# Two masked-attention layers on one core: roots per group on POOL, small vectors loaded as rows, a turned first step, and the copy of sums behind the first widening

## The chip, the cores and the metric

The kernel runs on one core of a Trainium2 chip. Its engines are TensorE (PE), VectorE (DVE), ScalarE (ACT), GpSimd (POOL) and SyncE (SP, used for DMA issues). The metric is device time in microseconds. Three runs of the kernel before took 452.68 (median), 451.41 and 452.87 us.

## The reference, cut to what matters

```python
# x (4096,128) f32; adj (4096,4096) int32, symmetric, about 0.8% ones, ones on the diagonal
H = x @ W_fc + b_fc                                   # layer 1
s = (H @ w_att[:128])[:, None] + (H @ w_att[128:])[None, :] + b_att
x = layernorm(x + softmax(where(adj > 0, s, -1e9), 1) @ H)
h = x @ W                                             # layer 2
e = (h @ a[:128])[:, None] + (h @ a[128:])[None, :]
e = where(e > 0, e, 0.01 * e)
x = layernorm(x + elu(softmax(where(adj > 0, e, -1e12), 1) @ h))
```

Layer 1's scores are a sum of a row term and a column term, so the row term falls out of the softmax: the kernel multiplies the 0/1 masks with exp(column term) times the features. Layer 2's leaky score needs a weight for each pair.

## The kernel before, in words

P = 128 rows make a tile, there are 32 tiles, four make a group (8 groups). The work has three stages.

**Preparation.** SP loads W of layer 1 and x in four parts; ACT loads W of layer 2. The attention vectors, the bias column and b_att are loaded as columns, one 4-byte element to a partition: `a_cols`, `b_col`, `b_att_sb`. On TensorE, 12 products of zeros (`WARM`, L1077) come first, then both W are transposed, multiplied with the vectors into `wa_ps` (L1086 to L1088) and copied into `wcat` by VectorE (`first_weights`, L637). A loop over 8 parts p follows: `turn_x` and `make_h` on TensorE, `turn_out`, `exp_logits` and `first_part` on ACT, `weigh` on VectorE, `last_part` on POOL. At p = 1 VectorE also runs `second_weights` (L652); from p = 2 to 5 it converts the first four adjacency tiles, which TensorE turns one place later. ACT copies the first turned masks (`store_masks(0)`) at p = 6. Behind the loop TensorE makes two small products from `second_weights`, and VectorE takes them in `take_weights` in step 1.

**Share one of the adjacency (layer 1's aggregation).** 32 steps k, each of four tiles of 128 rows x 1024 columns of int32 (512 KB each, 128 loads by SP through 12 buffers; a buffer is loaded again when VectorE has converted its tile). Step k of a queue: VectorE converts the next tiles to bytes (`convert`, L634) between its widenings (`widen`, L697); TensorE turns them (`turn_masks`, L974) and aggregates step k - 1 (`aggregate`, L987, 16 products); ACT widens ring buffers 0 and 2 (L430) and copies the turned masks to the store (`store_masks`, L421). Every fourth step ends a group: ACT copies its sums (`take_sums`, L436) before the two widenings, TensorE multiplies them back (`rows_back`, L1002), VectorE finishes (`sums_in`, `statistics1`, `shifts1`), POOL takes roots (`root1`), ACT normalizes (`norm1`).

**Layer 2.** From the masks now stored in SBUF: for each tile j ACT computes excess weights (`excess`, L468), VectorE masks them (`mask_in`, L772), TensorE multiplies. First for the row groups 0 to 4 (`NB` = 5), the first share; then for groups 5 to 7, the second share (called share two here), with TensorE's L1042. During the second share groups 0 to 4 are finished: `project` on TensorE, `invert` on VectorE at j % 4 == 3, `elu_parts` on ACT at j = 4, 8, ..., 20, `finish` on VectorE at j = 5, 9, ..., 21. Then once, for all 20 tiles: `roots` on POOL (L356, L359), `shifts` on VectorE at j = 23 (L815), and `norm` on ACT (L494) at j = 27 to 31, one group each, with a write of out behind each. VectorE waits at j = 28 for a flag product that TensorE makes after tile 26. Groups 5 to 7 are finished behind the last tile, in halves.

All queues are written out by hand and run in program order. An engine waits on semaphores; whatever stands behind a wait in its queue waits too.

## Time and profile before

| | us |
|---|---|
| median of 3 runs | 452.68 |
| the profiled execution | 453.23 |
| its span (first to last instruction) | 451.5 |
| TensorE products busy | 415.9 (92%) |
| VectorE busy | 340.9 (76%) |
| ACT busy | 342.0 (76%) |
| POOL busy | 55.0 (12%) |

A row of a timeline gives start, duration, engine, line, operation, out<-in with shapes, the count of instructions merged, and in brackets how long the engine idled before and what ended that. In the chain of waits each piece was released by the piece before it. "Busy by stretch" gives for each engine how long it was busy in a window of time.

### The profile page before, as it was taken

The page shows a single profiled execution, that of the slowest core. Times are in us where ns is not written, and L with a number is a line of the kernel's source. Part 1 is how long each engine was busy: PE and PEld are TensorE (multiplying, and loading weights), DVE is VectorE, ACT ScalarE, POOL GpSimd, SP SyncE. Part 2 cuts the span into 40 slices and gives each one's busy share as a digit, 9 for nine tenths or more (in the row PEclk, how much of TensorE's full clock was granted, in tenths as well). Part 3 has the DMA queues.
Part 4 walks back from the last instruction along what each step waited for, and adds up shares of the span by engine and source line. Part 5 has one row for each costly group of instructions (what it writes and reads, how often), then busy time and mean ns, then how long its engine had stood idle before and what let it go on. Part 6 is the DMA issues. An engine that isn't in the chain of part 4 may idle for free.

```text
span 451.5 us, 5511 instructions
## 1 busy us (share of the span) xinstructions
PE 415.9 (92%) x1818; PEld 256.4 (57%) x1818; DVE 340.9 (76%) x611; ACT 342.0 (76%) x428; POOL 55.0 (12%) x75
## 2 busy tenths in 40 slices
PE   5869999999999998989989999999999999997991
PEld 3757787878787876865434444444444444442350
DVE  1798878979798987867966676676767777786856
ACT  1566788887888888679698778778787777768954
POOL 1360002112020202022200000000000000005013
PEclk9887999999999999899999999999999999999996
DMA  6999999999997997800000000000000000000211
GB/s 218 410 358 316 397 409 409 407 409 406 407 405 306 349 395 261 301 2 0 0 0 1 1 0 0 0 0 1 0 0 1 0 1 1 1 0 23 70 36 62
DMA packets 23952, 71.82 MB, mean 159 GB/s; under 512 B 3185, under 2 KB 7538, under 8 KB 23922
## 3 DMA queue, kind: packets, MB, share of 16 engines
q1 hardware_dynamic: 23200, 71.38, 41.2%
q8 instruction: 16, 0.26, 0.2%
q10 hardware_dynamic: 722, 0.07, 0.1%
q14 instruction: 14, 0.11, 0.1%
HBM read 69.34 MB, written 2.10 MB: 158 GB/s over the span
## 4 chain that ended last, share of the span: by engine, by line
PE 62%; DVE 19%; ACT 9%; issue 3%; DMA 3%; POOL 2%; ACTq 0%; POOLq 0%; DVEq 0%
PE banks L1029 26%; PE banks L987 24%; DVE deep_ring L772 6%; PE banks L974 5%; PE banks L1042 3%; DVE mask L634 2%; ACT ring L430 2%; ACT deep_ring L468 2%; DVE ring L772 2%; DMA b_att_sb<-in_L_gnn_b_att 2%; PE banks L961 1%; DMA adj_sb<-in_adj 1%; ACT y L519 1%; PE banks L1002 1%; ACT ring L522 1%
## 5 line engine op out<-in xcount | busy, mean ns | idle before, releaser
L987 PE MATMUL banks<-ring,feat 128*128 128x512 f32 x512 | 128.3, 403 | 6.2 <-ACT ring L430 6.2
L1029 PE MATMUL banks<-ring,feats_all 128*128 128x512 f32 x300 | 129.3, 592 | 1.2 <-DVE ring L772 1.2
L772 DVE SCALAR_TENSOR_TENSOR ring<-ring,store 128x1536 f32<-128x1536 f32 x65 | 94.2, 1491 | 39.3 <-ACT ring L468 39.2
L987 PEld LDWEIGHTS banks<-ring,feat 128*128 128x128 f32 x512 | 95.7, 192 | 26.8 <-issue 4.7
L468 ACT ACTIVATE ring<-grow_a,minus,fac 128x1536 f32<-128x1536 f32 x64 | 92.8, 1454 | 23.7 <-PE banks L1029 22.2
L1029 PEld LDWEIGHTS banks<-ring,feats_all 128*128 128x128 f32 x300 | 56.8, 190 | 72.8 <-issue 64.8
L1042 PE MATMUL banks<-deep_ring,feats_all 128*128 128x512 f32 x180 | 80.2, 597 | 4.5 <-DVE deep_ring L772 4.5
L421 ACT COPY store<-banks 128x2048 uint16<-128x2048 uint16 x31 | 57.8, 1865 | 20.0 <-PE banks L974 20.0
L430 ACT CAST ring<-store 128x1024 fp32r<-128x1024 uint8 x62 | 62.7, 1049 | 4.8 <-PE banks L987 2.6
L772 DVE SCALAR_TENSOR_TENSOR deep_ring<-deep_ring,store 128x1536 f32<-128x1536 f32 x30 | 51.3, 1744 | 13.1 <-ACT deep_ring L468 13.1
L697 DVE CAST ring<-store 128x1024 fp32r<-128x1024 uint8 x66 | 45.2, 689 | 19.0 <-ACT store L421 11.5
L1042 PEld LDWEIGHTS banks<-deep_ring,feats_all 128*128 128x128 f32 x180 | 33.1, 190 | 45.9 <-issue 35.5
L634 DVE TENSOR_SCALAR mask<-store 128x1024 uint8<-128x1024 int32 x72 | 48.5, 715 | 0.0
L468 ACT ACTIVATE deep_ring<-grow_b,minus,fac 128x1536 f32<-128x1536 f32 x30 | 47.9, 1692 | 0.0
L974 PE MATMUL banks<-ident,mask 128*128 128x128 bf16 x512 | 37.4, 223 | 8.1 <-DVE mask L634 8.1
L634 DVE TENSOR_SCALAR mask<-adj_sb 128x1024 uint8<-128x1024 int32 x56 | 38.8, 726 | 2.7 <-DMA adj_sb<-in_adj 2.5
L974 PEld LDWEIGHTS banks<-ident,mask 128*128 128x128 bf16 x512 | 30.1, 99 | 16.8 <-issue 8.7
L334 POOL TENSOR_TENSOR var<-mv,eps 128x4 f32<-128x4 f32 x8 | 5.4, 679 | 160.6 <-DVE mv L729 160.6
L356 POOL TENSOR_TENSOR var<-mv,eps 128x20 f32<-128x20 f32 x1 | 1.6, 1641 | 180.1 <-DVE mv L808 180.1
L519 ACT ACTIVATE y<-banks,linv 128x128 f32<-128x128 f32 x20 | 5.7, 368 | 14.8 <-DVE linv L794 14.8
L442 ACT ACTIVATE x_sb<-y,shift,rstd 128x128 f32<-128x128 f32 x32 | 13.2, 485 | 2.9 <-DVE shift L735 2.9
L463 ACT ACTIVATE feats_all<-x_sb,nlow,low 128x127 f32<-128x127 f32 x30 | 14.4, 480 | 0.0
(141 smaller groups left out, 297.8 us busy)
## 6 DMA issues: line engine op xcount, KB each, us to landing
store<-in_adj SPq DMA_DIRECT2D x72, 512.0 KB, 7.3
adj_sb<-in_adj SPq DMA_DIRECT2D x56, 512.0 KB, 7.0
x_sb<-in_x SPq DMA_DIRECT2D x4, 512.0 KB, 7.6
out_x<-y SPq DMA_DIRECT2D x5, 256.0 KB, 2.1
out_x<-y SPq DMA_DIRECT2D x6, 128.0 KB, 1.7
store<-in_L_gnn_W ACTq DMA_DIRECT2D x1, 64.0 KB, 2.0
store<-in_L_gnn_W_fc SPq DMA_DIRECT2D x1, 64.0 KB, 2.3
a_cols<-in_L_gnn_a ACTq DMA_DIRECT2D x2, 0.5 KB, 4.7
```

The lines of the kernel that those rows point to most:

```text
L421: nc.scalar.copy(store[:, rows(g), c * QW:(c + 1) * QW].bitcast(U16), turned[:, k % 2].rearrange("p t q l -> p t (q l)").bitcast(U16)).the ...
L430: nc.scalar.copy(ring_slot(n), masks(k, n)).then_inc(grown_act, 1)
L442: last = nc.scalar.activation(x_sb[:, GROUP * g + n, :], y1[:, n, :], ACT.Identity, bias=shift1[:, n:n + 1], scale=rstd1[:, n:n + 1])
L463: nc.scalar.activation(to[:, 0:D - 1], x_sb[:, j, 0:D - 1], ACT.Identity, bias=nlow[:, j:j + 1], scale=low[:, j:j + 1])
L468: nc.scalar.activation(to, source, ACT.Relu, bias=minus1[:, :], scale=fac[:, j:j + 1]).then_inc(excess_ready, 1)
L634: nc.vector.tensor_scalar(mask8[:, i % 6, :], landing(i), 0.0, float(MASK_BYTE), ALU.is_gt, ALU.mult).then_inc(converted, 1)
L697: nc.vector.tensor_copy(ring_slot(n), masks(k, n)).then_inc(grown_dve, 1)
L772: nc.vector.scalar_tensor_tensor(out=r, in0=r, scalar=1.0, in1=m, op0=ALU.add, op1=ALU.mult).then_inc(weights_ready, 1)
L974: last = nc.tensor.transpose(turned[:, k % 2, t, m, :], rows_[:, m * P:(m + 1) * P], ident16[:, :])
L987: last = nc.tensor.matmul(acc[:, g % 2, :], feat[:, 2 * q + b, part, :], ring1[:, n, b * GROUP * P:(b + 1) * GROUP * P], start=(q == 0 and ...
L1029: ins = nc.tensor.matmul(acc_of(g), feats(j), ring[u][c][:, at_:at_ + BANK], start=j == 0, stop=last)
L1042: ins = nc.tensor.matmul(acc_of(g), feats(j), late_ring(j)[:, (g - NB) * BANK:(g - NB + 1) * BANK], start=j == 0, stop=j == TILES - 1)
```

## The change

Four parts. (1) The small vectors are loaded as rows on ACT's queue into `a_rows` (five rows), transposed by one small product into `a_ps` and copied to `a_cols`; b_att is loaded as one element and added by a product with a row of ones; W of layer 2 is loaded on SP ahead of x; `WARM` is 6. (2) `second_weights` moves behind the widenings of step 1, `take_weights` to step 3, the two small products to step 2; conversions, turns and the first copy of masks each come one place earlier, the first widening is put into the preparation, and the second half of step 1's masks is turned between the halves of the first aggregation. (3) At a group's end ACT's `take_sums` comes behind the widening of ring buffer 0. (4) In share two POOL runs `root` for each of groups 0 to 4, four operations of 4 columns, shift included; `shifts` on VectorE is gone; `norm(g)` on ACT stands at j = 10, 14, 18, 22, 26.

```diff
--- before.py
+++ after.py
@@ 51
...
 PLAIN = 5
-WARM = 12
+WARM = 6
 
@@ 115
...
         minus1, one = sb("minus1", [P, 1], F32), sb("one", [P, 1], F32)
-        b_col, row_mean, b_att_sb = (sb(n, [P, 1], F32) for n in ("b_col", "row_mean", "b_att_sb"))
-        a_cols = sb("a_cols", [P, 4], F32)
+        row_mean, b_att_sb = sb("row_mean", [P, 1], F32), sb("b_att_sb", [P, 1], F32)
+        a_cols = sb("a_cols", [P, 5], F32)
+        b_col = a_cols[:, 4:5]
         dconst, w1sd, a_sum = sb("dconst", [P, 4], F32), sb("w1sd", [P, 4], F32), sb("a_sum", [P, 2], F32)
@@ 156
...
         wT = prep(23, 0, [2 * D])
-        w_ps, wa_ps = banks[:, 0, 0:2 * D], banks[:, 1, 0:6]
+        a_rows = prep(19, 0, [D])[0:5, :]
+        w_ps, a_ps, wa_ps = banks[:, 0, 0:2 * D], banks[:, 1, 0:5], banks[:, 0, 2 * D:2 * D + 6]
 
@@ 185
...
             "prep_step", "w0_ready", "w1sd_ready", "w_made", "back_ready", "dconst_ready", "w_turned", "wT_ready", "wa_done"))
+        a_turned, a_ready = sem("a_turned"), sem("a_ready")
         x_turned, xT_ready, h_ready, e_ready, e_held, g_ready, hi_ready, feat_ready = (sem(n) for n in (
@@ 278
...
             sp.dma_start(w0, w_fc).then_inc(w_landed, 16)
+            sp.dma_start(w1[:, 0:D], w_gat).then_inc(w_landed, 16)
             for g in range(4):
...
                              x_rows[:, 4 * g:4 * g + 4, :]).then_inc(x_landed[g], 16)
-                if g < 2:
-                    sp.dma_start(a_cols[:, g:g + 1], w_att.rearrange("(s d o) -> s d o", s=2, o=1)[g]
-                                 ).then_inc(a_landed, 16)
             for i, (k, t, s, freed) in enumerate(plan):
@@ 350
...
 
-            def roots():
-                first = slice(0, GROUP * NB)
-                pool.wait_ge(var_ready, NB)
-                nc.gpsimd.tensor_tensor(var[:, first], mv[:, first, 1], eps[:, 0:1].to_broadcast([P, GROUP * NB]), ALU.add
-                                        ).then_inc(var_step, 1)
-                pool.wait_ge(var_step, 1)
-                nc.gpsimd.tensor_tensor(rstd[:, first], var[:, first], minus_half[:, 0:1].to_broadcast([P, GROUP * NB]),
-                                        ALU.pow).then_inc(rstd_ready, 1)
+            def root(g):
+
+                pool.wait_ge(var_ready, g + 1)
+                nc.gpsimd.tensor_tensor(var[:, rows(g)], mv[:, rows(g), 1], eps[:, :], ALU.add).then_inc(var_step, 1)
+                nc.gpsimd.tensor_tensor(shift[:, rows(g)], mv[:, rows(g), 0], minus1[:, :].to_broadcast([P, GROUP]),
+                                        ALU.mult).then_inc(var_step, 1)
+                pool.wait_ge(var_step, 2 * g + 2)
+                nc.gpsimd.tensor_tensor(rstd[:, rows(g)], var[:, rows(g)], minus_half[:, :], ALU.pow
+                                        ).then_inc(rstd_ready, 1)
+                pool.wait_ge(rstd_ready, g + 1)
+                nc.gpsimd.tensor_tensor(shift[:, rows(g)], shift[:, rows(g)], rstd[:, rows(g)], ALU.mult
+                                        ).then_inc(shift_ready, 1)
 
@@ 374
...
                 finish_dots(g)
-            roots()
+            for g in range(NB):
+                root(g)
             for g in range(NB, GROUPS):
@@ 386
...
         def _(act):
-            act.dma_start(w1[:, 0:D], w_gat).then_inc(w_landed, 16)
-            for s in range(2):
-                act.dma_start(a_cols[:, 2 + s:3 + s], a_gat.rearrange("(s d) o -> s d o", s=2)[s]).then_inc(a_landed, 16)
-            act.dma_start(b_col[:, :], b_fc.rearrange("(d o) -> d o", o=1)).then_inc(a_landed, 16)
-            act.dma_start(b_att_sb[:, :], b_att.to_broadcast([P, 1])).then_inc(a_landed, 16)
+            act.dma_start(a_rows[0:2, :], w_att.rearrange("(s d) -> s d", s=2)).then_inc(a_landed, 16)
+            act.dma_start(a_rows[2:4, :], a_gat.rearrange("(s d) o -> s (d o)", s=2)).then_inc(a_landed, 16)
+            act.dma_start(a_rows[4:5, :], b_fc.rearrange("(o d) -> o d", o=1)).then_inc(a_landed, 16)
+            act.dma_start(b_att_sb[0:1, :], b_att).then_inc(a_landed, 16)
             act.wait_ge(consts_ready, 6)
@@ 489
...
             def norm(g):
-                act.wait_ge(shift_ready, 1)
+                act.wait_ge(shift_ready, g + 1)
                 for t in range(GROUP * g, GROUP * g + GROUP):
@@ 532
...
                 first_part(p)
+                if p == PREPS - 3:
+                    store_masks(0)
                 if p == PREPS - 2:
-                    store_masks(0)
+                    widen(0, 0)
             for k in range(1, STEPS + 1):
                 g, s = (k - 1) // QUARTERS, (k - 1) % QUARTERS
-                if s == 0 and g >= 1:
-                    take_sums(g - 1)
                 for n in by_act(k - 1):
-                    widen(k - 1, n)
+                    if k > 1 or n > 0:
+                        widen(k - 1, n)
+                    if n == 0 and s == 0 and g >= 1:
+                        take_sums(g - 1)
                 if k == STEPS - 3:
@@ 594
...
                     elu_parts(j // 4 - 1)
-                if j >= TILES - NB:
-                    norm(j - TILES + NB)
+                if j % 4 == 2 and 2 <= j // 4 <= NB + 1:
+                    norm(j // 4 - 2)
             sums_off(NB)
@@ 639
...
                 nc.vector.tensor_copy(wT, w_ps).then_inc(wT_ready, 1)
+                dve.wait_ge(a_turned, 1)
+                nc.vector.tensor_copy(a_cols[:, :], a_ps).then_inc(a_ready, 1)
                 link(nc.vector.tensor_scalar(row_mean[:, :], row_mean[:, :], 1.0 / D, None, ALU.mult))
...
                 nc.vector.memset(dconst[:, 2:4], 0.0)
-                dve.wait_ge(a_landed, 16 * 6)
                 dve.wait_ge(wa_done, 1)
...
                 nc.vector.tensor_copy(w1sd[:, 0:2], wa_ps[:, 2:4])
-                nc.vector.tensor_copy(dconst[:, 1:2], wa_ps[:, 5:6])
-                nc.vector.tensor_tensor(dconst[:, 0:1], wa_ps[:, 4:5], b_att_sb[:, :], ALU.add).then_inc(dconst_ready, 1)
+                nc.vector.tensor_copy(dconst[:, 0:2], wa_ps[:, 4:6]).then_inc(dconst_ready, 1)
 
...
                 dve.wait_ge(dconst_ready, 1)
+                dve.wait_ge(a_ready, 1)
                 nc.vector.tensor_copy(last_rep, ident[:, P - 1:P].to_broadcast([P, P]))
-                link(nc.vector.tensor_scalar(w1sd[:, 2:4], w1sd[:, 0:2], b_col[:, :], None, ALU.mult))
+                link(nc.vector.tensor_scalar(w1sd[:, 2:4], w1sd[:, 0:2], b_col, None, ALU.mult))
                 nc.vector.tensor_copy(w1[:, D:D + 4], w1sd[:, :]).then_inc(w1sd_ready, 1)
@@ 808
...
 
-            def shifts():
-                first = slice(0, GROUP * NB)
-                dve.wait_ge(rstd_ready, 1)
-                dve.wait_ge(var_ready, NB)
-                nc.vector.scalar_tensor_tensor(out=shift[:, first], in0=mv[:, first, 0], scalar=-1.0,
-                                               in1=rstd[:, first], op0=ALU.mult, op1=ALU.mult).then_inc(shift_ready, 1)
-
             def late_finish(g, h):
@@ 844
...
                 weigh(p)
-                if p == 1:
-                    second_weights()
-                if 2 <= p < 2 + GROUP:
-                    convert(p - 2)
+                if 1 <= p < 1 + GROUP:
+                    convert(p - 1)
             for k in range(1, STEPS + 1):
@@ 872
...
                 if k == 1:
+                    second_weights()
+                if k == 3:
                     take_weights()
@@ 919
...
                     nc.vector.tensor_copy(flag[0:1, :], acc_of(0)[0:1, 0:1]).then_inc(flag_ready, 1)
-                if j == 4 * NB + 3:
-                    shifts()
             invert(NB)
@@ 1080
...
             nc.tensor.transpose(w_ps[:, D:2 * D], w1[:, 0:D], ident[:, :]).then_inc(w_turned, 1)
+            pe.wait_ge(a_landed, 16 * 4)
+            nc.tensor.transpose(a_ps, a_rows, ident[0:5, 0:5]).then_inc(a_turned, 1)
             turn_x(0)
             pe.wait_ge(wT_ready, 1)
-            pe.wait_ge(a_landed, 16 * 6)
+            pe.wait_ge(a_ready, 1)
+            pe.wait_ge(consts_ready, 6)
             nc.tensor.matmul(wa_ps[:, 0:2], wT[:, 0:D], a_cols[:, 0:2], start=True, stop=True)
             nc.tensor.matmul(wa_ps[:, 2:4], wT[:, D:2 * D], a_cols[:, 2:4], start=True, stop=True)
-            nc.tensor.matmul(wa_ps[:, 4:6], b_col[:, :].to_broadcast([P, P]), a_cols[:, 0:2], start=True, stop=True
+            nc.tensor.matmul(wa_ps[:, 4:5], b_col.to_broadcast([P, P]), a_cols[:, 0:1], start=True, stop=False)
+            nc.tensor.matmul(wa_ps[:, 4:5], ones[0:1, :], b_att_sb[0:1, :], start=False, stop=True)
+            nc.tensor.matmul(wa_ps[:, 5:6], b_col.to_broadcast([P, P]), a_cols[:, 1:2], start=True, stop=True
                              ).then_inc(wa_done, 1)
@@ 1094
...
                     turn_x(p + 2)
-                if 3 <= p < 3 + GROUP:
-                    turn_masks(p - 3)
-            pe.wait_ge(g_ready, PREPS)
-            pe.wait_ge(w1sd_ready, 1)
-            nc.tensor.matmul(h_ps[:, 0, 0, 0:D + 2], last_rep, w1[:, 0:D + 2], start=True, stop=True)
-            nc.tensor.matmul(h_ps[:, 0, 1, 0:4], ones, w1[:, D:D + 4], start=True, stop=True).then_inc(w_made, 1)
+                if 2 <= p < 2 + GROUP:
+                    turn_masks(p - 2)
             for k in range(1, STEPS):
...
                     turn_masks(i)
-                if k < STEPS - 1:
+                if 1 < k < STEPS - 1:
                     for i in half(k, 1):
                         turn_masks(i)
+                if k == 2:
+                    pe.wait_ge(g_ready, PREPS)
+                    pe.wait_ge(w1sd_ready, 1)
+                    nc.tensor.matmul(h_ps[:, 0, 0, 0:D + 2], last_rep, w1[:, 0:D + 2], start=True, stop=True)
+                    nc.tensor.matmul(h_ps[:, 0, 1, 0:4], ones, w1[:, D:D + 4], start=True, stop=True).then_inc(w_made, 1)
                 if k == STEPS - 2:
...
                     aggregate(k - 1, n)
-                    if k == STEPS - 1 and n % 2 == 1:
+                    if k in (1, STEPS - 1) and n % 2 == 1:
                         turn_masks(half(k, 1)[n // 2])
```

## Rows read from the trace of the kernel before

**Rows 1.** Busy by stretch: us, engines' busy us (count), PEclk, DMA share, GB/s.
```profile
118.20:138.70 20.50, 19.70 (x137) 16.22 (x137) 18.07 (x43) 17.43 (x18) 3.27 (x5) 1.00 1.02 407
...
396.00:429.00 33.00, 28.85 (x70) 11.77 (x68) 25.75 (x28) 27.08 (x39) 6.57 (x2) 1.00 0.09 32
```

**Rows 2.** Chain of waits, first 60 us: start us, us, what.
```profile
2.70 7.00 DMA b_att_sb<-in_L_gnn_b_att
...
11.13 1.76 PE banks L961 x8
...
16.26 1.17 DVE store L655
...
17.44 1.20 DVE w1sd L656
...
36.19 4.85 PE banks L987 x16
...
41.95 3.72 PE banks L987 x16
```

**Rows 3.** The page's DMA issues: count, KB each, us from issue to landing.
```profile
store<-in_L_gnn_W ACTq DMA_DIRECT2D x1, 64.0 KB, 2.0
```

**Rows 4.** Timeline of the preparation: start us, us, engine line op, [idle <-releaser].
```profile
6.54 0.66 PE L953 MATMUL banks<-ident,x_sb 128*128 128x128 f32 x4 [0.82 <-DMA x_sb<-in_x]
...
26.14 1.55 DVE L634 TENSOR_SCALAR mask<-adj_sb 128x1024 uint8<-128x1024 int32 x1
```

**Rows 5.** Timeline of share one, two borders of groups, 141 to 162 us.
```profile
141.29 0.69 DVE L697 CAST ring<-store 128x1024 fp32r<-128x1024 uint8 x1 [1.71 <-ACT store L421]
...
152.03 1.29 DVE L634 TENSOR_SCALAR mask<-adj_sb 128x1024 uint8<-128x1024 int32 x2
...
153.81 1.87 ACT L421 COPY store<-banks 128x2048 uint16<-128x2048 uint16 x1 [0.54 <-PE banks L974]
...
157.53 0.59 ACT L436 COPY sums<-banks 128x512 f32<-128x512 f32 x1 [0.30 <-PE banks L987]
...
158.01 2.00 ACT L430 CAST ring<-store 128x1024 fp32r<-128x1024 uint8 x2
...
159.20 3.00 PE L987 MATMUL banks<-ring,feat 128*128 128x512 f32 x12 [0.80 <-ACT ring L430]
...
161.80 0.69 DVE L697 CAST ring<-store 128x1024 fp32r<-128x1024 uint8 x1 [1.71 <-ACT store L421]
```

**Rows 6.** Adjacency loads issued from 105 to 108 us; conversion of the first.
```profile
L291 SPq DMA_DIRECT2D adj_sb<-in_adj x4: 327/328/328, 105.1 to 107.5; - x4
...
DMA to landing us min/median/max: 5.9/6.6/7.3
...
117.79 1.29 DVE L634 TENSOR_SCALAR mask<-adj_sb 128x1024 uint8<-128x1024 int32 x2
```

**Rows 7.** Timeline of share two: one of elu_parts' waits, then 396 to 429 us.
```profile
363.48 1.14 ACT L519 ACTIVATE y<-banks,linv 128x128 f32<-128x128 f32 x4 [3.41 <-DVE linv L794]
...
396.93 10.57 PE L1042 MATMUL banks<-deep_ring,feats_all 128*128 128x512 f32 x24 [0.34 <-DVE deep_ring L772]
...
406.94 3.42 DVE L772 SCALAR_TENSOR_TENSOR deep_ring<-deep_ring,store 128x1536 f32<-128x1536 f32 x2
...
408.83 4.93 POOL L359 TENSOR_TENSOR rstd<-var,minus_half 128x20 f32<-128x20 f32 x1
...
413.79 0.18 DVE L815 SCALAR_TENSOR_TENSOR shift<-mv,rstd 128x20 f32<-128x20 f32 x1 [3.43 <-POOL rstd L359]
...
414.01 1.65 ACT L494 ACTIVATE y<-y,shift,rstd 128x128 f32<-128x128 f32 x4 [2.10 <-DVE shift L815]
...
415.69 7.99 PE L1042 MATMUL banks<-deep_ring,feats_all 128*128 128x512 f32 x18 [1.55 <-DVE deep_ring L772]
...
423.92 5.07 DVE L772 SCALAR_TENSOR_TENSOR deep_ring<-deep_ring,store 128x1536 f32<-128x1536 f32 x3
```

**Rows 8.** Timeline of POOL beside masks in share one of layer two.
```profile
222.64 1.62 POOL L334 TENSOR_TENSOR var<-mv,eps 128x4 f32<-128x4 f32 x1 [16.02 <-DVE mv L729]
```

## The prediction

> **What bounds the kernel now.** I read the table by stretch first. In a stretch of share one of the adjacency pass TensorE is busy 19.7 of 20.5 us and the DMA engines are full (share 1.02, 407 GB/s); in the last third of share two TensorE falls to 28.85 of 33 us [rows 1]. So the end is set by TensorE nearly everywhere, and what can be won is in three places where it waits: the preparation, the borders between groups of four steps, and the end of share two. The chain of waits for the start shows a DMA of single 4-byte elements, b_att to 128 partitions, issued at 2.70 and landing at 9.70 us, then the first real products at 11.13, 2.4 us of VectorE work on the second layer's weights in the middle of the preparation, and the first aggregation at 36.19 [rows 2]. The timelines give the borders and the end.
>
> All sums are made against the profiled execution: 453.23 us, of which the span is 451.5; it lies 0.12% above the median of the runs shown, 452.68, and I take 0.5 us off at the end for that.
>
> **Part 1, the start.** The column DMAs go (w_att two, a_gat two, b column, b_att to 128 partitions); in their place are four of one or two rows on ACT's queue, a fifth small transpose on TensorE and a copy of it on VectorE, and b_att comes in by a product with a row of ones. ACT's fifth issue, b_att's, was made at 2.70 before [rows 2]; the fourth is made at about 2.2. A 64 KB load of whole rows lands 2.0 us after its issue [rows 3], b_att's column took 7.0 [rows 2]; the four rows land between 4.2 and 9.2. I take 4.5, since rows are what the nearer load moves. Moving W of the second layer to SP costs SP one issue (0.4 us), which puts x behind it, but two column loads between the x loads go from the same queue. The first x load was issued at 1.20 and TensorE took it at 6.54 [rows 4]: 7.0 if it only shifts, 4.9 if the columns held it up; I take 5.4. Halving the warm-up products costs nothing in itself: six or twelve, they end before x lands. So the products with the attention vectors start at about 5.8 and the first products of x at 7.0 in place of 11.13: 4.1 us.
>
> The second layer's weights (copy 1.17 and product 1.20 us, from 16.26 to 18.66 [rows 2]) leave VectorE's row in the preparation: 2.4 us. They run behind the first step's widening, some 0.5 us when POOL is idle. A conversion is 0.69 us alone and 1.55 beside POOL's 512-wide subtraction [rows 4]; those collisions stay. ACT's copy of the first masks (1.87 us, as in [rows 5]) now stands ahead of the last exponential but one place earlier, which delays the last group of features by up to 1.9 us; the first widening is then also early. Stepping through the queues, the last features are at 26.3, two conversions at 27.9, and the first aggregation begins at about 28.2: 8 us early.
>
> Part of it is given back at once. Only half the first step's masks are turned before that aggregation, the rest between its halves. ACT's next copy of masks waits for the last of them, and VectorE's next widening, with two conversions queued behind it, waits for ACT. From the first aggregation to the second: 4.2 (aggregation with two turns), 1.9 (copy), 0.65 (widening), 1.3 (two conversions), 0.35 (turn), 0.4 (the two small products moved here) = 8.8 us, where before it was 5.8 (36.19 to 41.95 [rows 2]). That leaves 5.0 us. The half clock is a price by itself: in the first aggregation before, sixteen products took 4.85 us [rows 2] against 3.72 in the second, and TensorE again idles some 3 us, now between the first and second; I put 1.0 us for it. take_weights (ten small operations on VectorE) lands in step 3; VectorE has 2.4 us idle in four steps [rows 1], so I take 0.2 us, of 0 to 1.4. Part 1: 3.8 us, between 1.5 and 6.
>
> **Part 2, the border of a group.** Before, ACT's copy of the sums must wait for the last aggregation (0.30 us after norm1's end), and two widenings come behind it; TensorE turns masks meanwhile and then idles 0.80 us for the first widening [rows 5]. Now that widening goes first. It needs only ring buffer 0, long free, so it is ready when the turning ends and the 0.80 us go. But the copies behind it don't come earlier by 0.80: ACT gains only its 0.30 us of idling, since it is busy without a break from the mask copy at 153.81 through norm1, both widenings and the copy of sums up to the next mask copy, and VectorE, waiting for that (1.71 us), then works without a break from 141.29 to the conversions that end at 153.32 [rows 5]. The turning behind those conversions is only 0.15 to 0.2 us late against them. So the period of 20.51 us (141.29 to 161.80) can fall to 20.0 and not to 19.7. Six borders lie ahead of the last group; the first has no norm1 and gains its whole 0.7; the others 0.47 each: 3.1 us, between 1.5 (0.25 each) and 4.8 (0.8 each). The seventh gains nothing, since TensorE waits for adjacency there.
>
> Cover that could go is the adjacency stream, already full. Four loads issued from 105.1 landed after 5.9 to 7.3 us, the first at 111, and its conversion began at 117.79 [rows 6]: 6.7 us ahead. TensorE would be 3.8 + 2.6 = 6.4 us earlier by the fifth border, but the stream also begins about 2.5 us earlier without the column loads, and keeps full where conversions now free buffers earlier. So the data stays some 4 us ahead, and the wait for it costs nothing. In the last group four buffers turn around by landing time, and this loop moves with the conversion that starts it.
>
> **Part 3, share two.** VectorE's one multiplication of 20 shifts goes, and with it its wait of 3.43 us for POOL's power of 20 (4.93 us) [rows 7]. What is late next: masks need ACT's values, TensorE needs masks. TensorE idles 4.15 us in these 33 us [rows 1], 1.55 of them just behind that wait. Ten masks of 1.69 from 406.94 end at 423.8; but the mask of tile 28 is followed by VectorE's wait for the flag (over at 423.9 before [rows 7]), which TensorE makes after tile 26: 23.4 us of products from 396.93, so 420.5 (four tiles took 10.57 [rows 7]). Three masks behind it end at 425.8 in place of 429.0 (423.92 + 5.07): 3.2 us. ACT's norms (1.65 us each [rows 7]) move from the last five tiles to tiles 10, 14, 18, 22 and 26, each two tiles behind elu_parts, where ACT waited 3.41 us a group for the next inversion [rows 7]: hidden. The last stands in front of four excesses and needs POOL's root. POOL now does four small operations per group, and beside masks each lasts until that mask ends (1.62 us for an addition of 4 [rows 8]): 7 to 8.5 us in all, so the fifth shift is ready near 414 to 415.5 where ACT would ask at 412. It makes excess 27 late by up to 3 us; most is taken up in the wait for the flag. I take 3.0 us, between 1.5 and 3.3. The writes of out go earlier and stay hidden; the tail behind 429.0 is unchanged.
>
> Sum: 3.8 + 3.1 + 3.0 = 9.9; 453.23 - 9.9 = 443.3, less 0.5 = 442.8.
>
> **Rivals.**
> A (chance 0.13): the rows or x land late, or the clock and the ACT-VectorE knot behind the first step eat the start, as the 7.0 us of the columns speak for. Part 1 is 0 to 1: 446.
> B (0.12): everything early is kept: start 7, borders 0.7 each (4.2), end 3.2: 438.5. For it speak the 8 us at the first aggregation; against it the queues behind that.
> C (0.08): the adjacency becomes the bound. The stream is already at 407 GB/s [rows 1], so parts 1 and 2 are cut to what it begins earlier and its slack, about 4: 445.5. Against it the lead of 6.7 us.
> D (0.06): slower. POOL's roots hold up VectorE in share two. VectorE is on the chain there after every finish; if each of four operations takes its length out of VectorE (conversions went from 0.69 to 1.55 beside POOL [rows 4]), five groups lose about 0.9 x 4 each, 18 us, against 9.9 won: 461. It decides from 2 us per group. Against it: two masks in a row took 3.42 us with POOL at work all the while [rows 7], the length of two undisturbed ones.
> The Trainium skill (SBUF — State Buffer, section "SBUF: two separate sides") says that VectorE operations with two SBUF inputs and GpSimd operations that read SBUF exclude each other, and the first to start keeps the port. By that rule D is possible whenever POOL is first; the trace agrees that POOL waits for masks, and shows no mask that waited for POOL.
>
> The forecast has 0.61. A measurement here tells 0.3% from no change (451.3 to 454.0). Range 438 to 447.5 leaves out D and the edges. Faster 0.92, within 0.3% 0.03, slower 0.05.
>
> **What would show it.** Right: first product of x at about 7; first aggregation near 28 and the second near 37; borders with no wait of TensorE for ACT and a period of 20.0; no wait of DVE for POOL at tile 23, the last mask near 3 us closer to the last finish; the tail from there 22.5 us as before. Wrong: small row loads landing after 6 us, waits of the conversion for DMA in mid stream, masks longer than 1.76 us, ACT norms that wait for POOL in every group.

## The result: 448.8 us, a quarter to a half of the gain that was forecast

| | before, us | after, us |
|---|---|---|
| median of 9 runs each, same chip | 451.41 (450.53 to 453.12) | 448.79 (448.03 to 451.02) |
| ratio, 95% interval | | 0.9942 (0.9921 to 0.9963) |
| profiled execution | 453.23 | 448.54 |
| its span | 451.5 | 446.8 |
| TensorE / VectorE / ACT / POOL busy | 415.9 / 340.9 / 342.0 / 55.0 | 415.6 / 338.0 / 340.6 / 74.8 |

The change is faster by 2.6 us in the medians and by 4.7 us in the two profiled executions; the forecast was 9.9. It lies 6 us above the predicted 442.8 and outside the range. All places below are read in the two profiled traces, so they must add up to 4.7. That pair flatters the change: the profiled execution before, 453.23, is slower than all nine runs before, and the medians have 2.1 us less than these places add up to. Ratios in this document are of fast runs alone; of all runs only the 448.25 of e1 below, the one that was profiled, counts as slow.

**The start lost 1.8 us instead of winning 3.8.** The chain of waits after (start us, us, what):

```profile
1.66 3.95 DMA x_sb<-in_x
5.65 1.12 PE banks L953 x4
...
9.82 1.75 PE banks L961 x8
...
25.61 1.77 ACT store L426
27.37 0.18 ACT store L416
...
28.38 3.25 DVE mask L642 x2
...
32.28 3.52 PE banks L987 x8
...
36.26 2.60 PE banks L987 x8
...
39.13 1.87 ACT store L426
...
43.78 3.74 PE banks L987 x16
```

Read it against [rows 2]. b_att's column of 7.0 us is gone and x is what TensorE waits for. The first products of x come at 9.82 instead of 11.13, and the first aggregation (L987) at 32.28 instead of 36.19: 3.9 us won. But the second aggregation starts at 43.78, where it started at 41.95: everything won, and 1.8 us more, is lost between the two. The size hangs on the pair: e3 and e4 below, with the start unchanged, have the second aggregation at 41.12 and 42.74, and e8, with the new start, at 42.92. The timeline shows the knot (start us, us, engine line op, [idle <-releaser]):

```profile
4.30 0.26 PE L1084 MATMUL banks<-ident,store 5*128 5x5 f32 x1
...
27.26 0.28 ACT L416 ACTIVATE store<-banks,dconst 128x4 f32<-128x4 f32 x1
...
39.13 1.86 ACT L426 COPY store<-banks 128x2048 uint16<-128x2048 uint16 x1 [8.68 <-PE banks L974]
...
41.03 0.69 DVE L706 CAST ring<-store 128x1024 fp32r<-128x1024 uint8 x1 [4.88 <-ACT store L426]
...
42.38 0.40 PE L974 MATMUL banks<-ident,mask 128*128 128x128 bf16 x4 [2.84 <-DVE mask L642]
```

The first row is the transposition of the five rows: they had landed by 4.3 us. In the last three, each engine waits for the one above it. The last quarter of step 1's masks is turned behind the second half of the first aggregation, so ACT idles 8.68 us for it; VectorE waits 4.88 us for ACT's copy; TensorE waits 2.84 us for the conversion that stands behind VectorE's widening.

**The borders won 3.5 us (forecast 3.1).** One border after, which answers to [rows 5], and the table by stretch for one period, which answers to [rows 1]:

```profile
140.47 0.69 DVE L706 CAST ring<-store 128x1024 fp32r<-128x1024 uint8 x1 [1.30 <-ACT store L426]
...
157.23 0.58 ACT L441 COPY sums<-banks 128x512 f32<-128x512 f32 x1
...
157.48 3.88 PE L987 MATMUL banks<-ring,feat 128*128 128x512 f32 x16
...
160.55 0.69 DVE L706 CAST ring<-store 128x1024 fp32r<-128x1024 uint8 x1 [1.30 <-ACT store L426]
```

```profile
117.40:137.50 20.10, 19.90 (x138) 16.25 (x138) 18.10 (x43) 17.33 (x18) 3.27 (x5) 1.00 1.03 409
```

The aggregation at the border runs its 16 products in one piece with no wait in brackets. The period is 160.55 - 140.47 = 20.08 us, before 20.51. VectorE waits 1.30 us per period where it waited 1.71, which is the 0.4 us. The first aggregations of the groups start at 57.70, 77.25, 97.34, 117.40, 137.48 and 157.56 on the chain of waits; from the second aggregation on, the six borders give 0.7, 1.1 and then four times 0.4 us.

**The last group of share one won another 1.2 us** that I had not forecast. There the chain is a loop of adjacency landings, as before, and the trace after leaves it 2.8 us earlier than the trace before, having entered it 1.6 us earlier.

**Share two won 1.8 us (forecast 3.0).** Its timeline and its table by stretch, which answer to [rows 7] and [rows 1]:

```profile
404.14 8.40 DVE L781 SCALAR_TENSOR_TENSOR deep_ring<-deep_ring,store 128x1536 f32<-128x1536 f32 x5
404.30 1.62 POOL L357 TENSOR_TENSOR var<-mv,eps 128x4 f32<-128x4 f32 x1 [6.56 <-DVE mv L817]
...
405.92 13.14 PE L1042 MATMUL banks<-deep_ring,feats_all 128*128 128x512 f32 x30 [1.23 <-DVE deep_ring L781]
...
410.96 1.65 ACT L499 ACTIVATE y<-y,shift,rstd 128x128 f32<-128x128 f32 x4 [1.88 <-POOL shift L364]
...
419.22 0.15 DVE L923 CAST flag<-banks 1x1 int32<-1x1 f32 x1 [1.59 <-PE banks L1151]
...
419.30 5.07 DVE L781 SCALAR_TENSOR_TENSOR deep_ring<-deep_ring,store 128x1536 f32<-128x1536 f32 x3
```

```profile
391.00:424.00 33.00, 30.78 (x77) 13.07 (x75) 27.41 (x36) 25.64 (x30) 11.54 (x8) 1.00 0.07 24
```

The 30 products now run unbroken where [rows 7] has a break of 1.55 us for POOL's power. The masks end at 424.37, 4.6 us earlier than before, of which 2.8 were won ahead of this share. The wait of 1.23 us in front of the 30 products stands as it was; the kernel before has it here:

```profile
408.73 5.42 PE L1042 MATMUL banks<-deep_ring,feats_all 128*128 128x512 f32 x12 [1.23 <-DVE deep_ring L772]
```

So: -1.8 + 3.5 + 1.2 + 1.8 = 4.7.

### The profile page after: what moved, and what is told of

Read it like the earlier page. It is cut to its first block, busy times and chain, and to the rows that moved or that the text cites. A ratio compares the mean times of both kernels' runs of the same rounds, so it can differ in the third digit from the quotient of the medians.

```text
span 446.8 us, 5522 instructions
## 1 busy us (share of the span) xinstructions
PE 415.6 (93%) x1817; PEld 256.3 (57%) x1817; DVE 338.0 (76%) x610; ACT 340.6 (76%) x428; POOL 74.8 (17%) x93
## 4 chain that ended last, share of the span: by engine, by line
PE 63%; DVE 21%; ACT 8%; DMA 3%; issue 3%; POOL 1%; SPq 0%; POOLq 0%; DVEq 0%
PE banks L1029 26%; PE banks L987 23%; DVE deep_ring L781 6%; PE banks L974 5%; PE banks L1042 5%; DVE mask L642 4%; DMA adj_sb<-in_adj 2%; ACT deep_ring L473 2%; DVE ring L781 2%; ACT y L524 1%; PE banks L1002 1%; ACT ring L527 1%; DVE ring L706 1%; DVE stats L814 1%; PE banks L961 1%
## 5 line engine op out<-in xcount | busy, mean ns | idle before, releaser
L987 PE MATMUL banks<-ring,feat 128*128 128x512 f32 x512 | 128.0, 402 | 1.5 <-ACT ring L435 1.5
L987 PEld LDWEIGHTS banks<-ring,feat 128*128 128x128 f32 x512 | 95.3, 192 | 21.0 <-ACT ring L435 1.7
L974 PE MATMUL banks<-ident,mask 128*128 128x128 bf16 x512 | 38.7, 221 | 13.7 <-DVE mask L642 13.7
L974 PEld LDWEIGHTS banks<-ident,mask 128*128 128x128 bf16 x512 | 29.7, 98 | 24.9 <-DVE mask L642 16.2
L357 POOL TENSOR_TENSOR var<-mv,eps 128x4 f32<-128x4 f32 x5 | 8.1, 1620 | 159.2 <-DVE mv L817 159.2
L335 POOL TENSOR_TENSOR var<-mv,eps 128x4 f32<-128x4 f32 x8 | 5.4, 680 | 161.1 <-DVE mv L738 161.1
L330 POOL TENSOR_TENSOR feat<-store,feat 128x512 fp32r<-128x512 f32 x8 | 10.8, 1350 | 18.0 <-ACT feat L421 18.0
```

The source lines that it names most:

```text
L974: last = nc.tensor.transpose(turned[:, k % 2, t, m, :], rows_[:, m * P:(m + 1) * P], ident16[:, :])
L987: last = nc.tensor.matmul(acc[:, g % 2, :], feat[:, 2 * q + b, part, :], ring1[:, n, b * GROUP * P:(b + 1) * GROUP * P], start=(q == 0 and ...
```

## The experiments

Each kernel ran beside the kernel before on the same chip (452.37, 452.72 and 452.23 us in the three sets). "Ratio" is against that, with its 95% interval. Where medians of different sets are compared, the kernels before differ by up to 0.5 us.

| kernel | what it is | us | ratio |
|---|---|---|---|
| e5_rows_alone | before + loads as rows | 447.13 | 0.9890 (0.9850 to 0.9930) |
| e11_rows_warm6 | the same with `WARM` 6 | 451.73 | 0.9982 (0.9959 to 1.0006) |
| e12_first_step_alone | before + the turned first step | 456.25 | 1.0087 (1.0060 to 1.0115) |
| e3_border_alone | before + the border's order | 449.76 | 0.9950 (0.9925 to 0.9976) |
| e4_share2_alone | before + roots per group | 451.05 | 0.9976 (0.9957 to 0.9995) |
| e1_turn_all_first | after, step 1 turned whole | 446.81 | 0.9852 (0.9799 to 0.9905) |
| e2_warm12 | after, `WARM` 12 | 447.36 | 0.9909 (0.9882 to 0.9935) |
| e6_all_first_warm12 | after + both | 443.38 | 0.9809 (0.9776 to 0.9843) |
| e7_exp_before_copy | e6 + copy of masks behind the last exponential | 442.56 | 0.9788 (0.9754 to 0.9821) |
| e8_finish_one_later | after + finish and norm one tile later | 448.85 | 0.9915 (0.9886 to 0.9944) |
| e9_old_first_step | after with the old first step and `WARM` 12 | 443.25 | 0.9794 (0.9761 to 0.9826) |
| e10_and_finish_later | e9 + e8's edit | 441.86 | 0.9768 (0.9741 to 0.9796) |

**First set: is it the order of the first step, or the warm-up?**

e1_turn_all_first and e2_warm12, each one edit on the kernel after:

```diff
-                if 1 < k < STEPS - 1:
+                if k < STEPS - 1:
                     for i in half(k, 1):
                         turn_masks(i)
...
-                    if k in (1, STEPS - 1) and n % 2 == 1:
+                    if k == STEPS - 1 and n % 2 == 1:
```
```diff
-WARM = 6
+WARM = 12
```


> The changed kernel, but all of the first step's masks are turned ahead of the first aggregation again, as in the kernel before. In the changed kernel the chain has the first aggregation at 32.28 us and the second at 43.78, and before 36.19 and 41.95. Theory T1 (turning the second half between the halves of the aggregation holds up ACT's mask copy, and through it VectorE and the next conversions): the first aggregation starts later, near 33.8, the second near 39.5, 4 us ahead of the changed kernel, and of these 3 to 4.5 us reach the end: ratio to the kernel before about 0.985, near 445 us. Rival T2 (the second aggregation is late because VectorE's work in the first steps and the half clock are late, whatever the order on TensorE): the second aggregation stays at 43 to 44 and the time at 448 to 449.

> The changed kernel with 12 warm-up products in place of 6. In the changed kernel TensorE ran at the half clock through the attention products (2.1 us for five pairs) up to 13.7 us; before, it had the full clock from 4.4 to 11.2 us. Theory T3 (the shorter warm-up is what cost the start): attention products 0.9 us, first product of x near 8.4 in place of 9.82. Under T1 the knot behind the first aggregation keeps most of the loss, so the time gains 0 to 1 us against the changed kernel. Rival T2 with the clock as the cause of the late second aggregation: gains 2 to 3 us, to about 446.

Against their kernel before, e2 is 5.0 us faster and e1 5.6 (6.8 by the four runs that its ratio rests on, median 445.6), where the change is 2.6. e2's interval overlaps the change's, and e1's runs are spread widely (441.15 to 448.25), so these two don't say what each edit is worth; e6 has both.

e3_border_alone and e4_share2_alone, parts 3 and 4 of the change alone on the kernel before:

```diff
-                if s == 0 and g >= 1:
-                    take_sums(g - 1)
                 for n in by_act(k - 1):
                     widen(k - 1, n)
+                    if n == 0 and s == 0 and g >= 1:
+                        take_sums(g - 1)
```
```diff
-            roots()
+            for g in range(NB):
+                root(g)
...
-                if j >= TILES - NB:
-                    norm(j - TILES + NB)
+                if j % 4 == 2 and 2 <= j // 4 <= NB + 1:
+                    norm(j // 4 - 2)
...
-                if j == 4 * NB + 3:
-                    shifts()
```


> The kernel before, with only ACT's copy of sums put behind the first widening. Theory: the period of a group goes from 20.51 to 20.07 us as in the changed kernel (the rest is held by ACT's and VectorE's unbroken work), first border 0.9, five more at 0.43, in all 3 us, ratio 0.9935. Rival R1: the period fell in the changed kernel only because its start was late and adjacency data ahead; then less than 1 us. Rival R2: the last group, paced by landing of adjacency, gives the gain back: 0 at the end.

> The kernel before, with only the roots per group on POOL, the shift there too, and the norms at tiles 10, 14, 18, 22 and 26. Theory: 1.8 us less, as the comparison of the traces from the last finish (406.65 and 403.84) to the end of the masks (429.0 and 424.4) has it; TensorE no longer waits 1.55 us for the mask behind POOL's power, but still waits for the mask behind the finish. Ratio 0.996. Rival as predicted: 3.0 us, 0.9935. Rival: 0, if the 1.8 us come from elsewhere.

The border is worth 2.6 us in the medians and the share's end 1.3. In e3's trace the six borders give 3.5 us from the second aggregation on (41.12 to 154.89, before 41.95 to 159.20), as in the trace after. e4's share two begins within 0.1 us of the kernel before's and its masks end 1.7 us earlier (427.28 against 428.99), with the same wait of 1.23 us in front of 30 unbroken products (timeline):

```profile
408.84 13.14 PE L1038 MATMUL banks<-deep_ring,feats_all 128*128 128x512 f32 x30 [1.23 <-DVE deep_ring L777]
```

**Second set: the rows alone, and both suspects removed.**

e5_rows_alone is part 1 of the change without `WARM` 6, on the kernel before. e6_all_first_warm12 is e1 and e2 together. e7_exp_before_copy adds to e6:

```diff
-                if p == PREPS - 3:
-                    store_masks(0)
                 if p == PREPS - 2:
+                    store_masks(0)
                     widen(0, 0)
```


> The kernel before with only the loads changed: the small vectors as rows on ACT's queue, turned by one product and copied, W of layer 2 on SP ahead of x, b_att by a product; 12 warm-up products and the old first step. Theory T3: with the full clock the first product of x starts near 8.9 us in place of 11.1, the first aggregation near 34 in place of 36.2, and 2 us reach the end: 450. Rival: the start is not bound by these loads any more but by VectorE in the preparation, and less than 0.7 us reach the end.

> The changed kernel with both: all masks of the first step turned ahead of the first aggregation, and 12 warm-up products. The first alone gave a second aggregation at 41.06 us (43.78 in the changed kernel), the second alone 40.26 with a half clock in it. Theory: the two add, since they act at different places: second aggregation near 39, group borders 4 us ahead of the changed kernel, but the last group is paced by adjacency loads turning through four buffers, so that at the end 2 to 4 us are left: 445 to 447. Rival: they act on the same wait, and it stays near 40.5 and 447.

> The kernel of e6, and ACT's first copy of masks behind the last exponential and the seventh part's copy again, the first widening right behind it. In the changed kernel that copy (25.51 to 27.37 us) made the last exponential, whose products were ready at 24.8, wait till 27.26, and VectorE's last features and the next two conversions behind it, while TensorE idled 4.3 us. Theory T4: these come 2 us earlier; first aggregation 1 to 2 us earlier (then held by ACT's widening), borders 1 us ahead of e6. Rival: the first aggregation waits for that widening, which is now later, so nothing is gained or up to 1 us is lost.

The chain of waits of e5, and then of e6:

```profile
1.21 4.53 PE banks L1079 x12
...
6.10 0.58 PE banks L954 x4
...
8.58 0.92 PE banks L962 x8
...
30.27 4.64 PE banks L988 x16
...
35.81 3.72 PE banks L988 x16
```
```profile
5.89 0.59 PE banks L953 x4
...
8.36 0.92 PE banks L961 x8
...
30.68 5.84 PE banks L987 x16
36.52 0.91 PE banks L974 x16
...
37.83 3.77 PE banks L987 x16
```

In both, the eight products of x take 0.92 us where they take 1.75 after, and four transpositions 0.59 where they take 1.12: TensorE is at 2.4 GHz there, and at 1.2 after. The chain of e5 begins with the twelve warm-up products, and behind them TensorE goes on to x without a wait. In e6 the step from the end of the first aggregation (36.52) to the start of the second is 1.3 us; after, it is 4.9 (38.86 to 43.78). e6 is 4.0 us faster than e2, which differs in the order of the first step alone, and their intervals are apart. From e1, which differs in the warm-up alone, it is 3.2 us at the second aggregation (41.06 in e1) and 2.2 between the medians (445.6 for e1), but these two intervals overlap. e5, with the old first step, has its second aggregation 2.0 us ahead of e6. e7's gain of 0.8 us on e6 lies within the intervals. Both e5 and e6 came out faster than I had expected: e5 by 2.9 us, with a first aggregation at 30.27 and not near 34, and e6 by 1.6 us under the range given.

e8_finish_one_later, on the kernel after:

```diff
-                if j % 4 == 1 and 1 <= j // 4 <= NB:
+                if j % 4 == 2 and 1 <= j // 4 <= NB:
                     finish(j // 4 - 1)
...
-                if j % 4 == 2 and 2 <= j // 4 <= NB + 1:
+                if j % 4 == 3 and 2 <= j // 4 <= NB + 1:
                     norm(j // 4 - 2)
```


> The changed kernel with VectorE's finish of each group one tile later (behind the masks of tiles 6, 10, 14, 18 and 22) and the norms one tile later. Theory T5 (what part 3 of the prediction left out is TensorE's wait for the mask of tile 22, which stands behind the last finish): that mask comes 2.6 us earlier, TensorE's wait of about 1.2 us ahead of tile 22 goes, the flag and the last mask come 1.2 us earlier, time 1 us less than the changed kernel. Rival: the same VectorE work lies ahead of tile 23 and the wait only moves there: 0.

The wait behind the last finish falls from 1.23 to 0.34 us (timeline):

```profile
403.13 5.42 PE L1042 MATMUL banks<-deep_ring,feats_all 128*128 128x512 f32 x12 [0.34 <-DVE deep_ring L781]
409.09 10.57 PE L1042 MATMUL banks<-deep_ring,feats_all 128*128 128x512 f32 x24 [0.54 <-DVE deep_ring L781]
```

A new wait of 0.54 us comes two tiles later. Share two takes 81.1 us from its first product to the last mask, after 82.0. The ratios (0.9915 here, 0.9942 after) are too uncertain to show these 0.9 us.

**Third set: the old first step kept, and the two suspects alone on the kernel before.**

e9_old_first_step is the kernel before with e5's, e3's and e4's edits; e10 adds e8's. e11_rows_warm6 is e5 with one line changed back to the change's value. e12_first_step_alone is part 2 of the change on the kernel before, with the columns and 12 warm-up products.

```diff
-WARM = 12
+WARM = 6
```
```diff
-                if p == 1:
-                    second_weights()
-                if 2 <= p < 2 + GROUP:
-                    convert(p - 2)
+                if 1 <= p < 1 + GROUP:
+                    convert(p - 1)
...
-                    if k == STEPS - 1 and n % 2 == 1:
+                    if k in (1, STEPS - 1) and n % 2 == 1:
```


> Rows, border and share two as in the changed kernel, but the first step and the preparation's order as in the kernel before, and 12 warm-up products. The rows alone brought the second aggregation to 35.81 us, against 43.78 in the changed kernel and 37.83 in e6, which has the new first step with all masks turned first. Theory T6 (the new first step gives nothing, even in its better form): second aggregation near 35.8, borders 1 to 2 us ahead of e6, time 0 to 1.5 us under e6's 443.4 since the last group waits for adjacency. Rival: early adjacency data is used up sooner and the border's gain goes, 445.

> The kernel of e9 with VectorE's finish and ACT's norm one tile later, as in e8. In e8 the last mask ended 81.1 us after the first product of share two, in the changed kernel 82.0, though the times of the two did not differ. Theory T5: 0.9 us less than e9 on the same chip, near 441.5. Rival: no difference in time.

> The rows alone (as e5, 447.1 us, 5.6 under the kernel before) with 6 warm-up products in place of 12. Theory T3: the half clock returns up to about 14 us, attention products 2.1 us and the first product of x near 9.8; the second aggregation 1.5 to 3 us later than in e5 (35.81), time 449 to 450. Rival: VectorE sets the preparation, and the warm-up makes less than 0.7 us.

> The kernel before with only the new first step (conversions, turns and mask copy one place earlier, second_weights behind step 1, take_weights in step 3, half of step 1's masks turned between the halves of the first aggregation); loads as columns, 12 warm-up products. Theory T1: the knot costs more than the earlier preparation gives: first aggregation near 33, second at 42 to 44, time 452 to 454. Rival, as predicted: the second aggregation 2 us or more earlier than 41.95, time 450.

The chain of waits of e11 and then of e12:

```profile
1.66 4.63 DMA x_sb<-in_x
...
10.51 1.75 PE banks L962 x8
...
19.75 1.49 PE banks L962 x8
...
22.52 1.46 PE banks L962 x8
...
35.16 4.64 PE banks L988 x16
...
40.71 3.72 PE banks L988 x16
```
```profile
32.64 3.52 PE banks L990 x8
...
36.62 2.38 PE banks L990 x8
...
39.27 1.88 ACT store L421
...
43.92 5.37 PE banks L990 x16
```

e11 loses nearly all that e5 had won: 4.6 us in the medians, with the intervals apart, and 4.9 at the second aggregation (40.71 against 35.81). Of these, 1.9 us are there at the first products of x (10.51 against 8.58) and 3.3 at the first exponential on the chain (14.13 against 10.87), where the clock is the higher one again in e11. The last 1.6 arise later in the preparation. There e11 has a second stretch at 1.2 GHz (granted clock 0.66 from 19 to 24 us, 1.00 in e5), the two rows of 1.49 and 1.46 us above; that this stretch makes the 1.6 us isn't shown. e12 is slower than the kernel before by 4.0 us, with the same knot as after (a copy of masks at 39.27 behind two halves) and a second aggregation that takes 5.37 us for what takes 3.72 at the full clock. I had expected less of both (449 to 450, and 452 to 454 us).

e9 is 9.0 us faster than the kernel before; e5, e3 and e4 alone give 5.6 + 2.6 + 1.3 = 9.5. These three parts add up. Its chain of waits at the first two aggregations, and then e2's, whose warm-up is the same and whose first step is the change's:

```profile
30.94 4.95 PE banks L984 x16
...
36.79 3.72 PE banks L984 x16
```
```profile
29.46 3.52 PE banks L987 x8
...
33.23 1.91 PE banks L987 x8
...
40.26 5.16 PE banks L987 x16
```

e2 begins 1.5 us earlier and reaches the second aggregation 3.5 us later, and then takes 5.16 us for it. Four kernels have the first step as the change has it; of these e8 and e12 also run their second aggregation at the lower clock (5.39 and 5.37), and only the trace after got away with 3.74.

e10 is the fastest kernel here, 441.86 us, 10.4 ahead of the kernel before, where the change is 2.6 ahead. Its last mask ends at 418.01 against e9's 418.91; that these 0.9 us make the 1.4 us between the medians isn't settled, since the intervals overlap.

## Why the prediction was wrong

**Part 1, the step that failed: "Halving the warm-up products costs nothing in itself".** I asked only whether the warm-up delays the first product. It also carries TensorE's clock over the time until x lands, and that I didn't ask, although [rows 2] had a sign of it: behind TensorE's wait for b_att the first eight products took 1.76 us before, too. With six products TensorE ran everything up to 13.7 us at 1.2 GHz: transposing x took 1.12 instead of 0.59 us, the vectors' products 2.1 (6.77 to 8.87) instead of 1.4. I had the first products of x at 7.0 and got 9.82. With twelve they come at 8.3 to 9.3, so I was also 1.3 us or more short with the full clock. In e5 0.7 of this is the warm-up itself: twelve products end at 5.45 (e10) to 6.41 us (e9), no longer ahead of x as I had written, and x is taken at 6.10 and not at 5.4. The other 0.9 are the transpositions and five pairs of small products, 2.5 us where I put 1.6. That the clock is the step that failed is shown by e11 against e5 (4.6 us, in the old order), and e1 against e6 points the same way.

**Part 1, "8.8 us" from the first to the second aggregation.** The mechanism was the one I described, but it took 11.5 us (32.28 to 43.78). The aggregation and its turns took 6.8 where I put 4.2 and 1.0 for the clock: the sixteen products alone took 6.1 us against 3.72, a price of 2.4 and not 1.0. The rest, 4.6 us for copy, widening, conversions, turn and small products, ran as priced. I took this as a small tax on an early start. The runs show it is the larger price: with the old order the first aggregation starts about as early (30.27 in e5, 30.94 in e9, against 29.46 in e2), and the second 3.5 us earlier (36.79 in e9, 40.26 in e2). The new first step won nothing that could be measured even with all masks turned first (e6 443.38 and e7 442.56, e9 443.25). As written it cost 4.0 us, both in e12, whose edit is the whole of part 2 of the change, and in e2 against e6, where only the order of turning differs. What I missed was the alternative: I compared the new chain with the kernel before, where the columns hid how early the old order could be, and not with the old order behind row loads.

**Part 1, the first aggregation at 28.2** came at 32.28. 2.8 us of this are the late first products. From them to the aggregation I had 21.2 us, and 22.5 passed; e2, which has the full clock in its first products, takes 20.5 (8.95 to 29.46), so the clock accounts for this rest too. Within it the copy of masks held the last exponential back by 1.8 us (25.61 to 27.37 on the chain), as said, and two conversions took 3.25 us beside POOL's subtractions where I had 1.6, which other parts made good. The row loads themselves went about as forecast: TensorE took the rows at 4.30 (forecast 4.5) and x at 5.65 (5.4).

**Part 2 was right** in mechanism and size: the period is 20.08 for 20.0, ACT's chain and not TensorE's wait sets the gain (0.43 us at the later borders, not 0.8), e3 alone gives 2.6. The second border gave 1.1 us where I had 0.47, in the trace after and in e3's alike; no run explains it.

**Part 3: right mechanism, the term was mis-sized.** The wait for POOL went, and no mask took longer than 1.76 us. The gain was 1.8, not 3.0. I had rightly let TensorE's products set the flag, but the term was too small: 23.4 us from the start of the four tiles to the flag product, products alone. It took 24.9 (394.13 to 418.99), since TensorE loses 1.23 us for tile 22's mask behind the last finish, a wait that the trace before has and that I left out. With it my 3.2 us become 1.7. e4 alone shows the same gain in its trace, and e8, where the wait is 0.34, supports the cause.

**The rivals.** A (0.13; "446") described the outcome best: the clock and the ACT-VectorE knot ate the start, though its 0 to 1 us for part 1 was still more than the -1.8 measured. The late landings that it named too did not occur. It deserved a larger chance: clock and knot were both noted in the text, and the clock was priced at 1.0 us in one place and at nothing in the other. B is refuted by the start. C: no conversion waited for a landing between 40 and 158 us; only the last group turned around by landings, in both kernels. D is refuted. The group of the 30 masks in share two (ns: least, median, most) is

```profile
L781 DVE SCALAR_TENSOR_TENSOR deep_ring<-deep_ring,store x30: 1723/1748/1759, 344.6 to 422.6; 128x1536 f32<-128x1536 f32 x30
```

No mask grew, and it was POOL that waited: its addition of four elements took 1.62 us beside a mask. That agrees with the exclusion that the Trainium skill states (SBUF — State Buffer, section "SBUF: two separate sides"), but no mask was seen to wait for POOL, so the other half of that rule was not seen here.

## What to carry to other kernels

Filler products ahead of the first load matter beyond their own end if the first real work runs at the clock that they leave: shorten them only after reading the durations behind them. Here twelve made TensorE take x up to 1.1 us later than six did (6.78 in e9, 5.65 after) and still had the first products 0.6 us earlier (9.25 against 9.82). When work is moved ahead of a long in-order block, ask which of its parts now finishes behind that block and who waits for it; here one quarter of a turn behind sixteen products made three engines wait in turn. Measure the parts of a change one by one: three of these four gave 9 us together, and one constant and one reorder took more than half of it away.

## What the runs showed of the hardware

- The clock column can read 1.00 at the start while TensorE runs at the lower clock. In the kernel after, the table by stretch says so for a stretch whose eight products took 1.75 us and not 0.92:

```profile
9.00:14.00 5.00, 5.00 (x26) 5.00 (x25) 1.09 (x6) 1.44 (x3) 0.00 (x0) 1.00 1.04 414
```

In e4 eight products took 1.75 us in the same stretch, behind a warm-up of twelve, and there the column reads 0.50. The durations of one shape are the better witness at the start.

- Every kernel here, with six or twelve warm-up products, spent the first aggregation partly at 1.2 GHz (16 products in 4.6 to 6.2 us, 3.72 at 2.4 GHz), behind a preparation in which TensorE had idled for conversions. How long differed without a pattern that I can name: e9 and e10 have the same start in their code and took 4.95 and 6.09 us. The aggregation itself loses 0.9 to 2.4 us; no run kept TensorE busy there, so what of it reaches the end is open.
- A load of single 4-byte elements to 128 partitions landed 7.0 us after its issue (b_att), where 64 KB in whole rows took 2.0. Beside the columns TensorE took x 5.0 to 5.3 us after its issue (before, e3, e4), and without them x landed after 3.84 to 4.63 (after, e1, e8, e11). That the columns held x up isn't separated from the move of W of layer 2, made in the same edit.
- The last group's loop of landings gave 1.2 us between the traces before and after without an edit in it, and e1's runs scattered over 7 us, for a cause that no run shows. Such sizes need repeated runs; one trace doesn't give them.
